# A Mamba-style mixer with a ternary FFN on 8 cores: new prologue, one weight ring, plain float32 B and C, and a new order of work in each step

## The chip, the cores and the metric

One Trainium2 chip, 8 cores, one launch, no traffic between the cores. Each core computes 128 tokens of one of four sequences and, for the state that they start from, also reads the 128 tokens before them (zeros in the first half of a sequence). The metric is the device time of the slowest core in microseconds.

## The reference

```
xn = layernorm(x)                                   # x: 4 x 256 x 512
z, xBC, dt = split(xn @ in_proj_w.T)                # 8192 | 8192 + 2*8*128 | 128
xBC = silu(causal_conv4(xBC) + conv_b)              # x: 128 heads x 64; B, C: 8 groups x 128
dt  = softplus(dt + dt_bias);  a = -exp(A_log) * dt
y   = state-space scan of (x * dt) with decay exp(cumsum a), B and C, + D * x
y   = y * silu(z);  y = y * rsqrt(mean over group(y*y) + eps) * norm_w
s   = y @ out_proj_w.T                              # 8192 -> 512
g   = silu(((silu(xn @ gate.T) * (xn @ up.T)) @ down.T))   # FF = 1792, weights -1, 0, 1 times a scale
out = x + s * g
```

## The kernel before, in words

The 8192 channels are 16 units of 512 (8 heads); two units share a group with its B and C. A software pipeline of 18 steps runs over them: step s projects unit a = s (x, and B/C when s is even), does the state-space products of unit b = s-1 and its gate, and puts unit c = s-2 out (y_transposes, y_high, y_low, put_out). An even and an odd step make a pair. Every engine has its own hand-written list of calls in the order of a step; they meet only through semaphores, so a call that waits holds all that is behind it on its engine.

Weights come as 105 items of 128 x 1024 float32 (the first, dt, half that), in the order of use: dt, then for each step bc (even steps), x0, x1, g0, g1, o0, o1. SP loads an item into one of NRAW = 7 raw buffers, ScalarE copies it rounded into one of 8 w_hi (high, L402), GpSimd subtracts to give w_lo (low, L317; the first four items VectorE, L604), and each product is three float32r products: hi x hi, hi x lo, lo x hi. SP waits for the low part of item n-7 before it loads item n.

The convolution is a first tap on ScalarE (first_tap, L413), three more on VectorE (conv, L615) and a SiLU on ScalarE (L421). The decay matrix of a group is 16 heads of exp(-relu(cum_t - cum_s)): the cumulated steps are stored to DRAM (L478), read back broadcast over the partitions (decay_rows, L264), then exponents (16 small operations, L444) and one exponential (decays, L450) on ScalarE; VectorE multiplies by the group's C-B products (decayed_gram, L630). Odd steps compute gram on TensorE (L955) and copy it (grams, L622). from_prev (L966) is the product with the 128 tokens before, from_own (L977) that with the core's own, both plain float32. VectorE then does scale_prev, add_own, add_prev, gated; add_group collects the output of a pair.

The FFN is 16 items, f = 0 to 15, one a step from step FFN_FROM = 1: eight projections (L995), then for each of four parts a transpose (L1002) and a down product (L1007). Its weights are loaded by GpSimd's queue (L329), its scale rows by SP.

The prologue is LayerNorm, transposes (L1016), the dt product (L1023), B/C of group 0, softplus (ScalarE L501 to L507), transposes of dt (L1029), sums over tokens by matmul with a triangular mask (L1034 to L1036), copies, then the store.

## Time and profile before

| what | value |
| --- | --- |
| median of 2 runs | 350.71 us (350.14 to 351.28) |
| the profiled execution, its own time | 354.0 us |
| its span on the slowest core (core 7) | 352.5 us |
| spans of the other cores | 340.3 to 349.7 us |
| TensorE, VectorE, ScalarE, GpSimd busy | 302.7, 268.2, 275.6, 262.3 us |
| moved by DMA | 78.00 MB, mean 221 GB/s |

The span is from the first to the last instruction on one core; 1.5 us of the execution lie outside it. Busy shares are means over stages with different limits, so the stages are read one by one. Matmul records overlap: their starts are read, not their lengths.

### The profile page before, as it was taken

How to read it: one execution, taken by the hardware profiler on the slowest of the kernel's cores; microseconds unless marked ns; L12 is line 12 of the kernel's file. 1: busy time of each engine (PE TensorE's matmuls, PEld its weight loads, DVE VectorE, ACT ScalarE, POOL GpSimd, SP SyncE). 2: the span in 40 equal slices, each digit the busy share in tenths (PEclk: the TensorE clock that was granted, in tenths of full speed). 3: DMA queues.
4: the chain of work that ended last, by engine and by line, in shares of the span. 5: the costliest groups of instructions: out<-in, count | busy, mean ns of one | idle time of the engine just before them, and what ended most of it. 6: DMA issues, size and time to landing. Idle time of an engine off the chain costs nothing.

```text
span 352.5 us, 7654 instructions; the slowest of 8 cores (340.3 to 352.5 us)
## 1 busy us (share of the span) xinstructions
PE 302.7 (86%) x2246; PEld 262.5 (74%) x2246; DVE 268.2 (76%) x517; ACT 275.6 (78%) x508; POOL 262.3 (74%) x133
## 2 busy tenths in 40 slices
PE   0639599799997999999998989998999899986765
PEld 0539598688895888988886969896989788873643
DVE  2633649597976879897959899888988898879673
ACT  0525799998859979898689999879988898975320
POOL 1104509997896959996997979995999599959500
PEclk9987699999998999999999999999999999999697
DMA  5976797699999995999789766967597658730000
GB/s 110 278 132 222 223 299 258 194 234 276 271 330 269 310 257 177 278 219 321 281 262 363 246 251 183 312 228 275 163 313 254 249 161 255 236 126 0 3 1 30
DMA packets 20920, 78.00 MB, mean 221 GB/s; under 512 B 2832, under 2 KB 4368, under 8 KB 19472
## 3 DMA queue, kind: packets, MB, share of 16 engines
q1 hardware_dynamic: 17856, 65.81, 61.3%
q0 software_dynamic: 1728, 11.01, 9.7%
q10 hardware_dynamic: 1296, 0.70, 1.1%
q8 instruction: 19, 0.31, 0.4%
q14 instruction: 21, 0.17, 0.2%
HBM read 77.18 MB, written 0.33 MB: 220 GB/s over the span
## 4 chain that ended last, share of the span: by engine, by line
PE 38%; DMA 19%; ACT 15%; issue 12%; DVE 7%; POOL 5%; SPq 3%; ACTq 0%; DVEq 0%; POOLq 0%
DMA w_raw<-in_w_items 18%; PE p_x L895 14%; POOL w_lo L317 5%; PE p_o L926 5%; PE p_g L912 5%; ACT w_hi L402 5%; PE p_bc L895 3%; PE p_y_own L977 3%; ACT decay L444 2%; SPq L259 2%; PE p_t L940 2%; ACT L421 2%; PE p_bc L1007 2%; PE p_t L947 1%; ACT y_hi L429 1%
## 5 line engine op out<-in xcount | busy, mean ns | idle before, releaser
L317 POOL TENSOR_TENSOR w_lo<-w_raw,w_hi 128x1024 fp32r<-128x1024 f32 x101 | 249.4, 2497 | 63.9 <-ACT w_hi L402 63.7
L402 ACT ACTIVATE w_hi<-w_raw 128x1024 fp32r<-128x1024 f32 (+1 forms) x105 | 106.8, 1053 | 21.4 <-DMA w_raw<-in_w_items 21.4
L615 DVE SCALAR_TENSOR_TENSOR x_conv<-p_x,conv_cols,x_conv 128x255 f32<-128x255 f32 (+2 forms) x192 | 77.6, 472 | 13.5 <-ACT x_conv L413 13.0
L895 PE MATMUL p_x<-xn_hi,w_hi 128*128 128x256 f32 x256 | 75.4, 295 | 4.5 <-DVE x_conv L615 4.5
L895 PE MATMUL p_x<-xn_lo,w_hi 128*128 128x256 f32 x256 | 74.1, 289 | 0.0
L895 PE MATMUL p_x<-xn_hi,w_lo 128*128 128x256 f32 x256 | 74.0, 289 | 0.0
L895 PEld LDWEIGHTS p_x<-xn_hi,w_hi 128*128 128x128 f32 x256 | 50.8, 199 | 5.4 <-issue 4.7
L630 DVE TENSOR_TENSOR decay<-decay,gram_own 128x1024 f32<-128x1024 f32 x16 | 51.4, 3213 | 0.0
L895 PEld LDWEIGHTS p_x<-xn_lo,w_hi 128*128 128x128 f32 x256 | 50.8, 199 | 0.3
L895 PEld LDWEIGHTS p_x<-xn_hi,w_lo 128*128 128x128 f32 x256 | 50.7, 198 | 0.0
L444 ACT ACTIVATE decay<-decay,cum 128x128 f32<-128x128 f32 x128 | 38.3, 392 | 2.2 <-DMA decay<-cum_rows_dram 2.2
L413 ACT ACTIVATE x_conv<-p_x,conv_bias,conv_cols 128x256 f32<-128x256 f32 x64 | 32.5, 562 | 5.2 <-PE p_x L895 5.2
L429 ACT ACTIVATE y_hi<-p_t,norm_w_cols 128x128 fp32r<-128x128 f32 x64 | 18.2, 366 | 22.6 <-PE p_t L947 22.6
L679 DVE SCALAR_TENSOR_TENSOR y_lo<-p_t,norm_w_cols,y_hi 128x128 fp32r<-128x128 f32 x64 | 17.9, 341 | 15.9 <-ACT y_hi L429 15.8
L926 PE MATMUL p_o<-w_hi,y_hi 128*128 128x512 f32 x64 | 27.5, 430 | 2.9 <-DVE y_lo L679 2.9
L940 PE MATMUL p_t<-ident,x_conv 128*128 128x128 f32 x128 | 20.0, 280 | 10.9 <-ACT x_conv L421 6.4
L912 PE MATMUL p_g<-w_hi,xn_hi 128*128 128x512 f32 x64 | 27.3, 427 | 2.2 <-POOL w_lo L317 2.2
L940 PEld LDWEIGHTS p_t<-ident,x_conv 128*128 128x128 f32 x128 | 14.9, 143 | 16.5 <-issue 15.0
L926 PE MATMUL p_o<-w_lo,y_hi 128*128 128x512 f32 x64 | 26.2, 409 | 0.0
L926 PE MATMUL p_o<-w_hi,y_lo 128*128 128x512 f32 x64 | 26.0, 407 | 0.0
L912 PE MATMUL p_g<-w_hi,xn_lo 128*128 128x512 f32 x64 | 25.6, 400 | 0.0
L912 PE MATMUL p_g<-w_lo,xn_hi 128*128 128x512 f32 x64 | 25.5, 399 | 0.0
(125 smaller groups left out, 577.5 us busy)
## 6 DMA issues: line engine op xcount, KB each, us to landing
w_raw<-in_w_items SPq DMA_DIRECT2D x104, 512.0 KB, 6.2
decay<-cum_rows_dram SPq DMA_DIRECT2D x8, 1024.0 KB, 8.8
ffn_w<-in_gate_t POOLq DMA_DIRECT2D x4, 896.0 KB, 14.0
ffn_w<-in_up_t POOLq DMA_DIRECT2D x4, 896.0 KB, 8.9
ffn_w<-in_down_t POOLq DMA_DIRECT2D x3, 1024.0 KB, 8.9
ffn_scale<-in_gate_s SPq DMA_DIRECT2D x4, 224.0 KB, 10.5
ffn_scale<-in_up_s SPq DMA_DIRECT2D x4, 224.0 KB, 11.4
x_tok<-in_x SPq DMA_DIRECT2D x2, 256.0 KB, 4.8
```

The costliest lines, as they stand in the source:

```text
L317: pool.tensor_tensor(wlo[n % NSPLIT][:, cs], raw[n % NRAW][:, cs], whi[n % NSPLIT][:, cs].bitcast(F32), ALU.subtract).then_inc(lo_pool, 1)
L402: act.activation(whi[n % NSPLIT][:, cs], raw[n % NRAW][:, cs], ACT.Copy).then_inc(w_hi_done, 1)
L413: act.activation(dst, src, ACT.Identity, scale=cw[:, col, TAPS - 1:TAPS], bias=cb[:, col:col + 1]).then_inc(tap0, 1)
L429: last = act.activation(yh[:, t, :], pt[:, t * P:(t + 1) * P], ACT.Copy, scale=nw[:, at:at + 1])
L444: last = act.activation(lm[g % 2][:, h, :], lm[g % 2][:, h, :], ACT.Relu, bias=cum[:, at:at + 1], scale=-1.0)
L615: dve.scalar_tensor_tensor(dst[:, s:], src[:, 0:n - s], cw[:, col, TAPS - 1 - s:TAPS - s], dst[:, s:], ALU.mult, ALU.add).then_inc(taps, 1)
L630: dve.tensor_tensor(part, part, gm[:, :].unsqueeze(1).broadcast_to([P, HPU, OWN]), ALU.mult).then_inc(m_done, 1)
L679: last = dve.scalar_tensor_tensor(yl[:, t, :], pt[:, t * P:(t + 1) * P], nw[:, at:at + 1], yh[:, t, :].bitcast(F32), ALU.mult, ALU.subtract)
L895: last = pe.matmul(bank[:, t * T:t * T + n], w[:, ks], a[:, k, T - n:T], start=k == 0 and m == 0, stop=k == KH - 1 and m == 2)
L912: last = pe.matmul(pg[:, :], a[:, k, own], w[:, ws], start=k == 0 and m == 0, stop=k == KH - 1 and m == 2)
L926: last = pe.matmul(po[:, :], a[:, t, :], w[:, ws], start=u % 2 == 0 and t == 0 and m == 0, stop=u % 2 == 1 and t == UT - 1 and m == 2)
L940: last = pe.transpose(pt[:, t * P:(t + 1) * P], xc[u % 2][:, t, tokens], ident[:, :])
```

## The change

- **Weights.** One ring of 15 buffers; an item's low part is written over its raw data (same place), and SP waits until the product that used item n-15 is done.
- **B and C** are no longer split: one plain float32 product of the raw item with xn in full (project_bc), 8 matmuls for 24. Their semaphores are now separate from those of x (bc_mm, x_mm and so on).
- **Prologue.** a = -exp(A_log) dt and its running sum are formed by head with a scan on VectorE before any transpose; the store of the sums to DRAM follows the first tap of B/C on ScalarE; eight heads' rows of group 0 are spread by TensorE (first_rows) and need no DRAM (FIRST_DIRECT = 8); the x projection of unit 0 begins ahead of the dt transposes; norm_w, D, the FFN's first loads and the down-scale row are loaded later.
- **FFN** items run one step later (FFN_FROM = 2), so that two fall in step 16.
- **Order.** New lists for all five engines in even steps, odd steps and the end (in the diff the indentation inside functions is cut by 12, and of the end's lists only part of VectorE's and TensorE's are kept). On VectorE the decayed gram stands ahead of gated in even steps, and right after grams, ahead of the taps, in odd steps; on TensorE gram stands between the two x halves.

```
-NRAW = 7
+NRING = 15
 NSPLIT = 8
 FFN_ITEMS = 16
-FFN_FROM = 1
+FFN_FROM = 2
+FIRST_DIRECT = 8
...
+def is_split(n):
+
+    return ITEMS[n][0] != "bc"
+
+
+SPLIT = [n for n in range(NITEMS) if is_split(n)]
+PLACE = {n: i for i, n in enumerate(SPLIT)}
...
 
-        raw = [sb(f"w_raw{n}", [P, IW]) for n in range(NRAW)]
+        with ExitStack() as same_place:
+raw_ring = [same_place.enter_context(nc.sbuf_tensor(f"w_raw{n}", [P, IW], F32)) for n in range(NRING)]
+        lo_ring = [sb(f"w_lo{n}", [P, IW], F32R) for n in range(NRING)]
...
+        def used(n):
+
+kind, u, p = ITEMS[n]
+return {"dt": (z_mm, 1), "bc": (bc_mm, u + 1), "x": (x_mm, 2 * u + p + 1),
+        "g": (g_mm, 2 * u + p + 1), "o": (out_mm, 2 * u + p + 1)}[kind]
+
...
-        if n >= NRAW:
-            wait_lo(sp, n - NRAW)
-        sp.dma_start(raw[n % NRAW][:, 0:width(n)], w_items[n, :, 0:width(n)]).then_inc(w_in[n % NRAW], 16)
+        if n >= NRING:
+            sp.wait_ge(*used(n - NRING))
+        sp.dma_start(raw(n), w_items[n, :, 0:width(n)]).then_inc(w_in[n % NRING], 16)
...
+        h0 = 0 if g else FIRST_DIRECT
+        sp.dma_start(flat(lm[g % 2][:, h0:HPG, :]),
+                     cum_dram[g * HPG + h0:(g + 1) * HPG, :].rearrange("h t -> (h t)")
                      .partition_broadcast(P)).then_inc(cum_in[g % 2], 16)
...
-    ahead = step_items(1)
-    for n in ahead[0:6]:
+    for n in step_items(1):
         weights(n)
+    sp.dma_start(d_row[:, :], d_in.partition_broadcast(P)).then_inc(row_in, 16)
+    sp.dma_start(nw[:, :], norm_w).then_inc(nw_in, 16)
     sp.wait_ge(rows_stored, 16)
     decay_rows(0)
     for s in range(1, UNITS):
-        ahead = step_items(s + 1)
+        if s == 1:
+            for n in step_items(2)[0:3]:
+                weights(n)
+            ffn_scale(0)
+            ffn_scale(1)
+        if s == 4:
+            sp.dma_start(down_row[:, :], down_s.partition_broadcast(P)).then_inc(down_row_in, 16)
...
+        ahead = step_items(s + 1)[3 if s == 1 else 0:]
...
-        if s < 2:
-            ffn_load(s)
+        if 1 <= s < 3:
+            ffn_load(s - 1)
...
         if s % 2 == 0:
+            for n in ahead[0:1]:
+                low(n)
             ffn_loads(s)
-            for n in ahead[0:6]:
+            for n in ahead[1:6]:
                 low(n)
         else:
-            for n in ahead[0:2]:
-                low(n)
             if c >= 1:
                 y_rstd(c // 2)
-            for n in ahead[2:5]:
+            for n in ahead[0:1]:
                 low(n)
             ffn_loads(s)
-            for n in ahead[5:7]:
+            for n in ahead[1:7]:
                 low(n)
...
+        if not is_split(n):
+            return
+        act.wait_ge(*loaded(n))
+        if PLACE[n] >= NSPLIT:
+            act.wait_ge(*used(SPLIT[PLACE[n] - NSPLIT]))
...
+        for h in range(0 if g else FIRST_DIRECT, HPG):
...
+    def first_exponents():
+
+        act.wait_ge(dt_done, 1)
+        act.wait_ge(rows_mm, 1)
+        for h in range(FIRST_DIRECT):
+            last = act.activation(lm[0][:, h, :], (po, pyo)[h // 4][:, h % 4 * OWN:(h % 4 + 1) * OWN], ACT.Relu,
+                                  bias=cum[:, h:h + 1], scale=-1.0)
+        last.then_inc(under, 1)
...
-    def start_decays():
+    def store_rows():
 
         act.wait_ge(rows_done, 1)
         act.dma_start(cum_dram, cum_rows[:, :]).then_inc(rows_stored, 16)
 
-        act.wait_ge(cum_done, 1)
-        act.activation(ecum[:, :], pyp[:, 0:NH], ACT.Exp).then_inc(ecum_done, 1)
-        act.activation(esuf[:, :], pyp[:, NH:2 * NH], ACT.Exp).then_inc(esuf_done, 1)
+    def start_decays():
+
+        act.wait_ge(dt_done, 1)
+        act.activation(ecum[:, :], cum, ACT.Exp).then_inc(ecum_done, 1)
+        act.wait_ge(sums_mm, 1)
+        act.activation(esuf, esuf, ACT.Exp).then_inc(esuf_done, 1)
...
+
+    a = 0
+    for n in step_items(0)[2:3]:
+        high(n)
     act.wait_ge(convp_in, 32)
-    act.wait_ge(nw_in, 16)
-
-    a = 0
     ahead = step_items(1)
-    for n in ahead[0:2]:
+    first_tap(BLOCKS * (a // 2))
+    store_rows()
+    for n in ahead[0:1]:
         high(n)
-    first_tap(BLOCKS * (a // 2))
-    for n in ahead[2:3]:
+    first_tap(block_of(a, 0))
+    for n in ahead[1:3]:
         high(n)
+    first_exponents()
     start_decays()
     for n in ahead[3:4]:
         high(n)
-    first_tap(block_of(a, 0))
-    for n in ahead[4:5]:
-        high(n)
+    silu_conv(block_of(a, 0))
     silu_conv(BLOCKS * (a // 2))
-    for n in ahead[5:6]:
-        high(n)
     first_tap(block_of(a, 1))
-    silu_conv(block_of(a, 0))
-    exponents(0)
     for s in range(1, UNITS):
         a, b, c = s, s - 1, s - 2
         ahead = step_items(s + 1)
         if s % 2 == 0:
+            first_tap(BLOCKS * (a // 2))
             y_high(c)
-            first_tap(BLOCKS * (a // 2))
             silu_conv(block_of(b, 1))
-            ffn_high(s - FFN_FROM)
             first_tap(block_of(a, 0))
-            for n in ahead[0:1]:
-                high(n)
-            first_tap(block_of(a, 1))
-            for n in ahead[1:3]:
-                high(n)
-            gate(b)
-            for n in ahead[3:5]:
+            for n in ahead[0:2]:
                 high(n)
             silu_conv(BLOCKS * (a // 2))
-            ffn_silu(s - FFN_FROM)
-            squares(c)
-            silu_conv(block_of(a, 0))
-            for n in ahead[5:6]:
+            first_tap(block_of(a, 1))
+            for n in ahead[2:3]:
                 high(n)
-            decays(s // 2)
-        else:
-            first_tap(block_of(a, 0))
-            if c >= 0:
-                y_high(c)
-            silu_conv(block_of(b, 1))
-            if c >= 0:
-                squares(c)
-            if s == 1:
-                decays(0)
-            for n in ahead[0:1]:
-                high(n)
-            first_tap(block_of(a, 1))
             ffn_high(s - FFN_FROM)
-            for n in ahead[1:4]:
+            for n in ahead[3:4]:
                 high(n)
             silu_conv(block_of(a, 0))
             for n in ahead[4:5]:
                 high(n)
+            ffn_silu(s - FFN_FROM)
+            for n in ahead[5:6]:
+                high(n)
             gate(b)
-            for n in ahead[5:7]:
+            decays(s // 2)
+            squares(c)
+        else:
+            if s == 1:
+                exponents(0)
+                decays(0)
+            ffn_silu(s - FFN_FROM)
+            first_tap(block_of(a, 0))
+            if c >= 0:
+                squares(c)
+                y_high(c)
+            silu_conv(block_of(b, 1))
+            for n in ahead[0:2]:
                 high(n)
+            first_tap(block_of(a, 1))
+            ffn_high(s - FFN_FROM)
+            for n in ahead[2:6]:
+                high(n)
+            gate(b)
+            for n in ahead[6:7]:
+                high(n)
+            silu_conv(block_of(a, 0))
             if (s + 1) // 2 < G:
                 exponents((s + 1) // 2)
-            ffn_silu(s - FFN_FROM)
 
...
-    for n in step_items(0):
+    low(0)
+    for c in range(2):
+        cs = slice(c * P, (c + 1) * P)
+        dve.tensor_copy(xf[:, :, cs], px[c][:, :].rearrange("p (k t) -> p k t", k=KH)).then_inc(full_done, 1)
+    for n in step_items(0)[0:2]:
         low(n)
...
     dve.wait_ge(dtt_done, 1)
+    dve.wait_ge(ea_done, 1)
+    dve.tensor_scalar(adt_t[:, own], dt_t[:, own], ea_col[:, 0:1], -1.0, ALU.mult, ALU.mult).then_inc(adt_done, 1)
     dve.tensor_scalar(dt_t[:, prev], dt_t[:, prev], flag[:, 0:1], None, ALU.mult).then_inc(dtt_done, 1)
+    dve.wait_ge(const_done, 5)
+    dve.wait_ge(adt_done, 1)
+    dve.tensor_tensor_scan(cum_rows[:, :], one[:, 0:1].broadcast_to([P, OWN]), adt_t[:, own], 0.0,
+                           ALU.mult, ALU.add).then_inc(rows_done, 1)
+    dve.wait_ge(dtt_done, 2)
+    dve.tensor_scalar(adt_t[:, prev], dt_t[:, prev], ea_col[:, 0:1], -1.0, ALU.mult, ALU.mult).then_inc(adt_done, 1)
+    for n in step_items(0)[2:3]:
+        low(n)
     dve.wait_ge(dt_tr, 1)
-    dve.tensor_copy(flat(dt), pt[:, 0:2 * NH]).then_inc(dt_done, 1)
-    dve.wait_ge(dt_done, 1)
-    dve.wait_ge(ea_done, 1)
-    dve.scalar_tensor_tensor(adt[:, :, :], dt[:, :, :], -1.0,
...
         if s % 2 == 0:
+            add_own(c)
             scale_prev(c)
-            add_own(c)
             add_prev(c)
+            decayed_gram(b)
             gated(c)
-            decayed_gram(b)
             y_low(c)
             conv(BLOCKS * (a // 2))
             x_dt_prev(b)
             conv(block_of(a, 0))
             x_dt_own(b)
+            if s >= FFN_FROM:
+                ffn(s - FFN_FROM)
             conv(block_of(a, 1))
             skip(b)
-            ffn(s - FFN_FROM)
         else:
             if c >= 0:
                 scale_prev(c)
                 add_own(c)
                 add_prev(c)
                 gated(c)
+            grams(b // 2)
+            decayed_gram(b)
             conv(block_of(a, 0))
-            grams(b // 2)
             if c >= 0:
                 y_low(c)
+            x_dt_prev(b)
             if c >= 1:
                 y_variance(c // 2)
-            x_dt_prev(b)
-            if s == 1:
-                decayed_gram(0)
-            if s > 1:
-                decayed_gram(b)
-            ffn(s - FFN_FROM)
+            if s >= FFN_FROM:
+                ffn(s - FFN_FROM)
             x_dt_own(b)
+            skip(b)
             conv(block_of(a, 1))
-            skip(b)
             if c >= 1:
                 add_group(c // 2)
 
     s, b, c = UNITS, UNITS - 1, UNITS - 2
+    add_own(c)
     scale_prev(c)
-    add_own(c)
     add_prev(c)
     gated(c)
     decayed_gram(b)
     y_low(c)
     x_dt_prev(b)
+    ffn(s - FFN_FROM)
     x_dt_own(b)
     skip(b)
-    ffn(s - FFN_FROM)
-
-    c = UNITS - 1
-    scale_prev(c)
+    ffn(s + 1 - FFN_FROM)
+    scale_prev(b)
+    add_own(b)
+    add_prev(b)
...
+    def project_bc(g):
+
+        at = AT["bc", g, 0]
+        pe.wait_ge(*loaded(at))
+        if g == 0:
+            pe.wait_ge(full_done, 2)
+        after(pe, f_free, 2 * g - FFN_FROM)
+        after(pe, gram_done, g)
+        for t in range(2):
+            n = CHALO if t else T
+            for k in range(KH):
+                ks = slice((t * KH + k) * P, (t * KH + k + 1) * P)
+                last = pe.matmul(pbc[:, t * T:t * T + n], raw(at)[:, ks], xf[:, k, T - n:T],
+                                 start=k == 0, stop=k == KH - 1)
+        last.then_inc(bc_mm, 1)
...
+        pe.wait_ge(rows_done, 1)
+        pe.wait_ge(adt_done, 2)
         pe.transpose(pt[:, 0:NH], dt_t[:, prev], ident[:, :])
-        pe.transpose(pt[:, NH:2 * NH], dt_t[:, own], ident[:, :]).then_inc(dt_tr, 1)
-
-    def decay_sums():
-        pe.wait_ge(adt_done, 1)
-        pe.matmul(pyo[:, 0:OWN], adt[:, 1, :], mask[:, :], start=True, stop=True).then_inc(sums_mm, 1)
-        pe.matmul(pyp[:, 0:NH], mask[:, :], adt[:, 1, :], start=True, stop=True)
-        pe.matmul(pyp[:, NH:2 * NH], later[:, :], adt[:, 0, :], start=True, stop=True).then_inc(sums_mm, 1)
+        pe.transpose(pt[:, NH:2 * NH], dt_t[:, own], ident[:, :])
+        pe.transpose(pt[:, 2 * NH:3 * NH], adt_t[:, prev], ident[:, :])
+        pe.transpose(pt[:, 3 * NH:4 * NH], cum_rows[:, :], ident[:, :]).then_inc(dt_tr, 1)
+
+    def suffix_sums():
+        pe.wait_ge(dt_done, 1)
+        pe.matmul(esuf, later[:, :], adt_prev, start=True, stop=True).then_inc(sums_mm, 1)
+
+    def first_rows():
+        pe.wait_ge(rows_done, 1)
+        for h in range(FIRST_DIRECT):
+            last = pe.matmul((po, pyo)[h // 4][:, h % 4 * OWN:(h % 4 + 1) * OWN],
+                             ident[:, h:h + 1].broadcast_to([P, P]), cum_rows[:, :], start=True, stop=True)
+        last.then_inc(rows_mm, 1)
...
     a = 0
-    project("bc", a // 2, 0)
+    project_bc(a // 2)
+    project(a, 0)
     dt_transposes()
-    decay_sums()
-    project("x", a, 0)
-    project("x", a, 1)
+    first_rows()
+    suffix_sums()
+    project(a, 1)
     for s in range(1, UNITS):
         a, b, c = s, s - 1, s - 2
         if s % 2 == 0:
-            project("bc", a // 2, 0)
-            project("x", a, 0)
+            project_bc(a // 2)
+            project(a, 0)
             y_transposes(c)
+            project(a, 1)
+            x_transposes(b, prev)
             gate(b)
-            project("x", a, 1)
-            x_transposes(b, prev)
+            x_transposes(b, own)
+            if s >= FFN_FROM:
+                ffn(s - FFN_FROM)
             put_out(c)
-            x_transposes(b, own)
             from_prev(b)
-            ffn(s - FFN_FROM)
             from_own(b)
         else:
-            project("x", a, 0)
-            project("x", a, 1)
+            project(a, 0)
+            gram(b // 2)
             if c >= 0:
                 y_transposes(c)
-            gram(b // 2)
+            project(a, 1)
             gate(b)
             x_transposes(b, prev)
-            ffn(s - FFN_FROM)
+            if s >= FFN_FROM:
+                ffn(s - FFN_FROM)
             x_transposes(b, own)
             if c >= 0:
                 put_out(c)
+            from_own(b)
             from_prev(b)
-            from_own(b)
 
     s, b, c = UNITS, UNITS - 1, UNITS - 2
-    ffn(s - FFN_FROM)
     y_transposes(c)
     gate(b)
     x_transposes(b, prev)
+    ffn(s - FFN_FROM)
     x_transposes(b, own)
+    ffn(s + 1 - FFN_FROM)
     from_prev(b)
     from_own(b)
     put_out(c)
-
-    c = UNITS - 1
-    y_transposes(c)
-    put_out(c)
+    y_transposes(b)
+    put_out(b)
```

## Rows read from the trace of the kernel before

**Rows 1.** Busy time by stretch of the span, slowest core (engines in us, instructions, granted clock, DMA share, GB/s).
```profile
core 7: us, PE busy (x) PEld busy (x) DVE busy (x) ACT busy (x) POOL busy (x), PEclk, DMA share, GB/s
0.00:30.00 30.00, 12.21 (x64) 11.38 (x65) 10.88 (x20) 7.57 (x12) 3.00 (x13) 0.90 0.80 191
...
38.00:42.00 4.00, 2.47 (x11) 2.50 (x12) 3.62 (x8) 2.12 (x5) 2.33 (x2) 0.50 1.01 320
...
84.00:118.00 34.00, 31.02 (x216) 26.27 (x216) 26.68 (x53) 28.37 (x58) 28.03 (x14) 0.95 0.98 292
...
136.00:211.00 75.00, 71.24 (x553) 62.30 (x553) 64.15 (x125) 66.86 (x125) 67.30 (x33) 1.00 0.84 268
...
247.70:284.50 36.80, 35.34 (x282) 30.72 (x279) 31.74 (x62) 33.68 (x63) 33.18 (x16) 1.00 0.72 244
```
**Rows 2.** Timeline of TensorE, first matmul of steps 2, 4, 6, 8, 10, 16 (start, us).
```profile
55.94 0.39 PE L895 MATMUL p_bc<-xn_hi,w_hi 128*128 128x256 f32 x1
...
95.21 0.39 PE L895 MATMUL p_bc<-xn_hi,w_hi 128*128 128x256 f32 x1
...
135.99 0.38 PE L895 MATMUL p_bc<-xn_hi,w_hi 128*128 128x256 f32 x1
...
172.53 0.38 PE L895 MATMUL p_bc<-xn_hi,w_hi 128*128 128x256 f32 x1
...
211.28 0.38 PE L895 MATMUL p_bc<-xn_hi,w_hi 128*128 128x256 f32 x1
...
321.46 0.50 PE L1007 MATMUL p_bc<-ffn_w,hidden_hi 128*128 128x512 f32 x1
```
**Rows 3.** The chain that ended last, even step 12 (start, us, what).
```profile
248.16 2.92 PE p_bc L895 x24
251.08 2.91 PE p_x L895 x24
253.99 0.44 PE p_t L947 x4
254.43 2.77 PE p_g L912 x12
...
260.50 2.77 PE p_o L926 x12
...
263.71 0.86 PE p_y_prev L966 x2
264.57 1.84 PE p_bc L1007 x8
266.41 1.08 PE p_y_own L977 x32
```
**Rows 4.** Timeline of VectorE, prologue and odd step 13.
```profile
27.96 0.29 DVE L749 COPY cum<-p_y_prev 128x128 f32<-128x128 f32 x1 [0.56 <-PE p_y_prev L1036]
...
39.30 1.17 DVE L754 TENSOR_TENSOR dt_prev<-dt,exp_suffix 128x128 f32<-128x128 f32 x1
...
52.14 1.21 DVE L630 TENSOR_TENSOR decay<-decay,gram_own 128x1024 f32<-128x1024 f32 x1
...
278.93 3.36 DVE L630 TENSOR_TENSOR decay<-decay,gram_own 128x1024 f32<-128x1024 f32 x1
```
**Rows 5.** Groups by form, whole span (count | busy us, mean ns | idle before).
```profile
L317 POOL TENSOR_TENSOR w_lo<-w_raw,w_hi 128x1024 fp32r<-128x1024 f32 x101 | 249.4, 2497 | 63.9 <-ACT w_hi L402 63.7
L402 ACT ACTIVATE w_hi<-w_raw 128x1024 fp32r<-128x1024 f32 x104 | 106.1, 1057 | 21.4 <-DMA w_raw<-in_w_items 21.4
```
**Rows 6.** Waits of SP's own queue (total us, times, longest).
```profile
SPq L283 <- DMA cum_rows_dram<-cum_rows: 22.1, 1, 22.1
```
**Rows 7.** The chain that ended last, prologue.
```profile
8.65 22.29 DMA w_raw<-in_w_items
```
**Rows 8.** Timeline of ScalarE, exponents of group 0.
```profile
42.37 4.79 ACT L444 ACTIVATE decay<-decay,cum 128x128 f32<-128x128 f32 x16 [2.25 <-DMA decay<-cum_rows_dram]
```
**Rows 9.** Timeline of TensorE, two idle times (in brackets) and what ended them.
```profile
39.53 0.55 PE L895 MATMUL p_x<-xn_hi,w_hi 128*128 128x256 f32 x1 [4.52 <-DVE x_conv L615]
...
327.09 1.09 PE L947 MATMUL p_t<-ident,y 128*128 128x128 f32 x4 [4.42 <-DVE y L673]
```

190 lines of the change are left out of this document (88 added, 102 removed).

## The prediction

> **What bounds the kernel now.** I read the table of stretches first, then the start of each even step on TensorE, the chain, and last the two engines whose order is written by hand around the long operations. In a late pair of steps TensorE is busy 35.34 of 36.80 us, ScalarE 33.68, GpSimd 33.18, VectorE 31.74, with DMA at 0.72 [rows 1]: four engines in order, each over 85% full, and TensorE nearest to its floor. So inside the pairs only TensorE's gaps can be won. The even steps' starts divide the 352.5 us: 55.9 before step 2; 155.3 for the four pairs 2 to 9 (38.8 each); 110.2 for the three pairs 10 to 15 (36.7 each); 31.0 from step 16 to the end [rows 2]. I treat the four parts one by one.
>
> The chain gives TensorE's work by piece: B and C projection 2.92, half an x projection 2.91, four transposes 0.44, gate 2.77, output 2.77, from_prev 0.86, down projection 1.84, from_own 1.08 [rows 3]. A late even step is one of each with a second x half and three sets of transposes, gram in the odd step being another 0.4: 2.92+5.8+1.3+5.54+0.86+1.84+1.08 = 19.3, and it takes 19.3 (248.16 to 267.49, the end of from_own): no gap. The odd step's pieces make 15.8 and it takes 17.5, so 1.7 us per pair is gap. It lies where VectorE runs the decayed gram, from 278.93 for 3.36 us [rows 4], ahead of hidden_lo and x_dt_own, for which from_own stands. In the early pairs the ring runs dry instead: between 84 and 118 us DMA is 0.98 busy at 292 GB/s and the granted clock 0.95 [rows 1].
>
> **B and C in plain float32.** It removes 8 of 104 full-size high copies (8 x 1.057 = 8.5 us of ScalarE) and 8 of 101 low parts (8 x 2.497 = 20 us of GpSimd) [rows 5]; per pair 1.06 and 2.5 us. On TensorE 24 matmuls (2.92) become 8. from_prev is the nearest plain float32 product: 512 columns in 0.86, 1.68 ns a column [rows 3]; 4 x 256 + 4 x 132 columns then take 2.6. Bounds: 2.6, and 2.92 if each of the 16 passes pays for a 128x128 weight load. I take 2.6, since from_prev's own loads are in its 0.86: -0.3 a pair. Neither ScalarE nor GpSimd ends a late pair, so their relief is worth nothing by itself; it covers the new order.
>
> **Prologue (steps 0 and 1).** Now SP queues eight items, then stands 22.1 us for the stored rows [rows 6], because the rows come out of sum matmuls after the softplus and the store stands in ScalarE's queue behind high copies that wait for slow loads: the chain has 22.29 us of weight DMA from 8.65 on [rows 7]. Between 0 and 30 us DMA is 0.80 busy at 191 GB/s [rows 1]; the change takes FFN weights, scale rows and the down-scale row (some 1.6 of 5.7 MB) out of that stretch, 7 to 8 us of transfer. Walking the new order with these durations: step sizes' product ends at 17.0 (now 16.9; its low part now waits behind xn_lo, +0.3); B/C projection to 19.9, first x half to 22.8, where TensorE now stands idle for the softplus. Softplus done at 19.7, three small VectorE operations and the scan to 21.3. The scan is not in the trace: bounds 0.29 and 1.17 us (the cheapest and the costliest 128-column operations of this stretch) [rows 4]; I take 0.4, and all of it lies beside the x half. Rows are stored from 21.1, landed at 24 in place of 35, so step 2's seven items, all within 15 slots, are queued by 30. Four transposes, eight row products (8 x 0.22 at the plain rate), suffix sum: 22.8 to 25.4, then the second x half to 28.3 and the first half of step 1 to 31.2. There ScalarE is late: three high copies, eight exponents (0.3 each, by 16 in 4.79 [rows 8]), two exponentials, a table load, two SiLUs, so first_tap of the second half stands at 32 to 33 and its taps end at 35.2; TensorE waits about 3 to 4 us for them, now 4.52 [rows 9]. After such a gap the clock is at 1.2 GHz (38 to 42 us: 0.50) [rows 1], and I charge 2 us again. Second half to 39, gate to 42, SiLU behind eight exponents, exp and two table loads at 41.2, transposes, x_dt, from_own, from_prev: step 2 at 48, against 55.94. Bounds 46 (no clock loss) and 52 (rows' round trip as long as now). Gain 8 us.
>
> **Ring of 15.** Raw 7 + low 8 become one ring of 15 used in place, so a load may run 15 items ahead of TensorE instead of 7 ahead of GpSimd; the same memory. SP now waits for matmuls (used), behind it stand decay_rows and ffn_scale. By the walk decay_rows is queued once from_own of the step before has run, 17.8 us into the pair (now 25.3), and lands 9 us later: in time for exponents at 34. Demand in an early pair is 13 items, 1.05 MB of rows, 1.8 MB of FFN weights and 0.46 of scales, 10.1 MB: 34.6 us at 292 GB/s [rows 1], under TensorE's pair. What goes is the shortage in pairs 2 to 5 (39.3 and 40.8 us a pair, against 36.5 of steps 6 and 7 [rows 2]).
>
> **New order, late pair.** I walk TensorE and fit the others. Even step: B/C 2.6, x 5.5, y_transposes 5.95, x 8.85, x_transposes 9.3, gate 12.1, transposes and FFN transposes 13.0, output 15.85, from_prev 16.7, from_own 17.8. gated(c) now stands behind the decayed gram: 0.6+0.6+0.8, 3.36, 0.6 from time 0 gives 5.4, just ahead of y_transposes at 5.5. y_high follows at 6.95, y_low 8.0, taps, x_dt_own 13.6: no gap. Odd step: x 20.7, gram 21.15, then VectorE has grams 21.65, decayed gram to 25.0, taps 27.35, y_low 28.4; x_transposes needs y_low and could go at 27.3: a gap of 1.05. After it FFN, x_dt_own 31.9, output, from_own, from_prev: 35.9. ScalarE's exponents end 2 us into the next step, but its first use there is at 2.6. So 35.9 a pair, with the gap moved, not gone: 3 x 35.9 = 107.7, now 110.2. Gain 2.5. Bounds: 34.85 (no gap) and 37.8 (VectorE enters the even step 2 us late, as it does now with add_group: then gated comes 2 us late).
>
> **Early pairs.** FFN projections (8 matmuls) make the even step 1.2 longer, the odd 0.2 shorter: 36.9, I take 37.0. The first starts with ScalarE late (exponents end 6 to 7 us into step 2): 38.5. Sum 38.5 + 3 x 37 = 149.5, now 155.3. Gain 5.8, bounds 0 and 10. GpSimd's ffn_load is moved behind one low part of 2.4 us; its weights are needed 20 us later, so nothing.
>
> **Tail.** Now the last FFN product stands first and y_transposes waits 4.42 us [rows 9], since gated comes after the last taps, add_group and three more operations. The new tail has add_group done, y_transposes 2.3 us in, gate to 5.6, decayed gram and y_low 6.4, transposes, both FFN steps inside VectorE's work, from_own 10.9, output 13.7; last transposes 14.2, y_high, y_low 16.3, output to 19.2, two VectorE operations and a 2 us store: 25 to 26. FFN one step later puts 1 us of TensorE and 1.1 us of VectorE work here; it lies beside the y_low chain; without that cover it costs 2. I take 27 against 31.0. Gain 4, bounds 0 and 6.
>
> **Sum.** 8 + 5.8 + 2.5 + 4 = 20.3: span 332.2 against 352.5, own time 333.7 against 354.0. The median of before is 3.3 us below its profiled time, so 330.5.
>
> **Rivals.** (1) The decayed gram meets an idle GpSimd. It took 1.21 us at 52.14, when GpSimd had nothing to do, and 3.36 at 278.93 beside it [rows 4]. The new order has no high copy between about 17 and 25 us of a pair, GpSimd has a twelfth less work, and may be dry by 24; then the gap of 1.05 goes in all seven pairs: 323. Against: by the walk GpSimd is busy until 24.3. The Trainium skill (SBUF — State Buffer, "SBUF: two separate sides") says that the pair of ports is locked exclusively, so an operation with two SBUF inputs waits until a GpSimd operation that reads SBUF is over; by that rule only the moment of issue counts, and the two values of the rows fit it. (2) DMA is the bound of the early pairs: at the 268 GB/s of 136 to 211 us [rows 1] the 48 MB wanted between 24 us and step 10 take 179 us, so step 10 starts at 203 and not 197.5: 336.5. For: the prologue is compressed, the bytes are not. (3) VectorE enters even steps 2 us late: seven times 1.9 = 13 us back: 344. (4) Slower: the decayed gram ahead of gated is exposed whole, 3.36 us on top of 35.9 to 37, and y_transposes, y_low, x_transposes pass it on in every pair. It decides from 20.3/7 = 2.9 us a pair; at 3.36 the result is 354, 1% slower. Against: TensorE has 5.5 us of products in front of y_transposes. (5) Plain float32 is not cheaper, or rows arrive late: prologue gains nothing, 339.
>
> **Chances.** Forecast 0.50 (326 to 334), (1) 0.12, (2) 0.16, (3) 0.10, (4) 0.04, (5) 0.08. A measurement of this kernel tells about 2% from no change. Cases up to 343.7 hold 0.90, those within 2% 0.07 (part of 3 and of 4), beyond 0.03. The range takes in (1), (2), (5) and most of (3): 322 to 343.
>
> **What the profile will show.** Step 2's first matmul near 48; SP's wait for stored rows under 12 us; B/C in 16 records of about 2.6 us in all; late pairs at 35.9 with a gap ahead of the odd step's x_transposes that y_low ends; GpSimd busy near 240; tail at 27. The prediction fails if ScalarE's queue, at over 90% of the shorter pair, makes GpSimd or TensorE wait for high copies, or if TensorE's clock falls in new gaps.

## The result and the profile after

The changed kernel takes 377.1 us (median of 12 runs, 369.1 to 380.8) where the kernel before takes 351.6 (10 runs, 349.3 to 352.8). In seven of the 12 runs some cores of one die ran at a lower granted clock than the rest and set the time; the other five have a median of 370.4 us, and the ratios and the times given below are those of such undisturbed runs. The ratio is 1.055, 95% interval 1.050 to 1.060: slower, where 330.5 us and faster were forecast. The profiled execution took 370.4 us; its slowest core, core 5, has a span of 368.8 us, and the other seven lie between 359.9 and 366.5, so the loss is on every core.

The first view is TensorE's timeline: where each even step begins, the first matmul of the B and C projection. It answers to [rows 2]. Columns are start, duration, engine, line, operation. Step 16 begins when the two `from_prev` products of the last row are over, at 341.84 (340.88 and the 0.96 that such a pair takes).

```profile
48.56 0.38 PE L941 MATMUL p_bc<-xn_full,w_raw 128*128 128x256 f32 x1
...
91.37 0.38 PE L941 MATMUL p_bc<-xn_full,w_raw 128*128 128x256 f32 x1
...
135.42 0.38 PE L941 MATMUL p_bc<-xn_full,w_raw 128*128 128x256 f32 x1
...
179.60 0.38 PE L941 MATMUL p_bc<-xn_full,w_raw 128*128 128x256 f32 x1
...
223.86 0.38 PE L941 MATMUL p_bc<-xn_full,w_raw 128*128 128x256 f32 x1
...
267.51 0.38 PE L941 MATMUL p_bc<-xn_full,w_raw 128*128 128x256 f32 x1
...
304.75 0.38 PE L941 MATMUL p_bc<-xn_full,w_raw 128*128 128x256 f32 x1
...
340.88 1.12 PE L1028 MATMUL p_y_prev<-x_dt_prev,gram_prev 128*128 128x512 f32 x2
```

The four parts of the prediction, us of the slowest core's span:

| part | before | forecast | after |
|---|---|---|---|
| to step 2 | 55.9 | 48.0 | 48.6 |
| steps 2 to 9, four pairs | 155.3 | 149.5 | 175.3 |
| steps 10 to 15, three pairs | 110.2 | 107.7 | 118.0 |
| step 16 to the end | 31.0 | 27.0 | 27.0 |
| span | 352.5 | 332.2 | 368.8 |

Prologue and tail came out as forecast, to 0.6 us. Of the 36.6 us between forecast and result 36.1 are in the pairs, and most of that in four of them: those that begin with steps 4, 6, 8 and 10 last 44.05, 44.18, 44.26 and 43.65 us, the last two pairs 37.24 and 37.09. The first takes 42.8 on this core and 36.9 to 39.1 on the seven others.

The second view is the table of stretches of core 5. It answers to [rows 1]; the columns are the same.

```profile
core 5: us, PE busy (x) PEld busy (x) DVE busy (x) ACT busy (x) POOL busy (x), PEclk, DMA share, GB/s
0.00:30.00 30.00, 17.45 (x116) 16.65 (x117) 13.68 (x29) 14.26 (x28) 8.68 (x16) 1.00 0.67 188
38.00:42.00 4.00, 4.00 (x24) 3.74 (x24) 2.76 (x6) 3.97 (x6) 0.00 (x0) 0.82 0.99 332
84.00:118.00 34.00, 27.93 (x191) 24.12 (x191) 27.71 (x46) 23.93 (x46) 25.14 (x13) 0.90 0.72 236
...
179.00:223.00 44.00, 37.96 (x273) 33.60 (x271) 34.94 (x63) 32.59 (x62) 29.61 (x16) 0.92 0.72 232
267.00:304.00 37.00, 34.90 (x269) 30.28 (x268) 29.58 (x62) 34.28 (x68) 30.16 (x15) 1.00 0.79 265
```

In the slow pair (179 to 223) no engine is full any more: DMA fell to 0.72 and 232 GB/s, TensorE stands idle for 6 of 44 us, and its granted clock is 0.92. This is a queue of waits, not a full resource. The third view, the waits of the slowest core in total (engine, line, what it waited for, us in total, times, longest), names the queue. The last three lines are one chain: `y_transposes` waits for `gated` on VectorE, `y_high` for `y_transposes`, `y_low` for `y_high`.

```profile
POOL w_lo L362 <- ACT w_hi L445: 58.3, 10, 14.1
POOL y_rstd L386 <- DVE y_var_eps L743: 54.6, 8, 7.8
ACT y_hi L476 <- PE p_t L1011: 40.5, 8, 8.8
...
PE p_t L1011 <- DVE y L726: 27.2, 5, 6.1
DVE y_lo L734 <- ACT y_hi L476: 25.9, 7, 7.0
```

The timelines of VectorE, GpSimd and TensorE around step 8 (starts 179.60) show what `gated` waits for. They answer to the decayed gram of [rows 4].

```profile
174.20 0.56 POOL L386 TENSOR_TENSOR y_rstd<-y_var_eps,minus_half 128x1 f32<-128x1 f32 x1 [7.40 <-DVE y_var_eps L743]
174.72 0.59 POOL L374 DMA_DIRECT2D ffn_w<-in_gate_t  x1
175.34 14.01 POOL L362 TENSOR_TENSOR w_lo<-w_raw,w_hi 128x1024 fp32r<-128x1024 f32 x6
...
182.22 8.22 DVE L683 TENSOR_TENSOR decay<-decay,gram_own 128x1024 f32<-128x1024 f32 x1
190.36 0.68 DVE L726 TENSOR_TENSOR y<-p_g,y 128x512 f32<-128x512 f32 x1
...
191.29 1.09 PE L1011 MATMUL p_t<-ident,y 128*128 128x128 f32 x4 [6.04 <-DVE y L726]
192.03 0.56 PE L958 MATMUL p_x<-xn_hi,w_hi 128*128 128x256 f32 x1
```

The decayed gram lasts 8.22 us, not 3.36. GpSimd's six low parts run from 175.34 to 189.35, and the decayed gram ends 1.09 us after that, which is close to its whole time beside an idle GpSimd (1.21). So VectorE was let in only when the run was over: three further low parts began while it stood. Such a wait past the next boundary between low parts is called a lockout below. The same operation in steps 4, 6 and 10 lasts 8.25 us, on all eight cores 8.21 to 8.27. TensorE idles 6.04 us and comes back at the lower clock (granted 0.54 from 192.0 to 196.9): the next matmul takes 0.56 us, and the x half behind it 4.90 us in place of 2.97. Against this stands the gap of the odd step, which is gone in these pairs. 37.0 + 6.0 + 1.9 - 1.0 makes 43.9; measured 44.2.

In the later pairs the FFN needs a weight load only in odd steps, and the picture changes:

```profile
262.39 15.13 POOL L362 TENSOR_TENSOR w_lo<-w_raw,w_hi 128x1024 fp32r<-128x1024 f32 x6
...
269.31 1.23 DVE L683 TENSOR_TENSOR decay<-decay,gram_own 128x1024 f32<-128x1024 f32 x1
...
280.04 0.59 POOL L374 DMA_DIRECT2D ffn_w<-in_down_t  x1
280.65 11.83 POOL L362 TENSOR_TENSOR w_lo<-w_raw,w_hi 128x1024 fp32r<-128x1024 f32 x5
...
289.86 3.71 DVE L683 TENSOR_TENSOR decay<-decay,gram_own 128x1024 f32<-128x1024 f32 x1
```

The run at 262.39 has no DMA issue ahead of it; the decayed gram at 269.31 gets in between its third and fourth low part and takes 1.23 us, and the run is 1.1 us longer for it. The one at 289.86 ends at 293.57, once more 1.09 after the end of the run that stands behind a DMA issue (292.48); it only costs 3.71 because it was issued 0.2 us before the end of the fourth low part of five, with one left to wait for. So a pattern stands in the trace: a GpSimd run that starts directly behind a DMA issued by GpSimd holds VectorE's two-input operation off to its end, another one only to the end of the operation at hand. The kernel before never issued its decayed gram in a run directly behind a DMA issue (17.5 us or more lay between), so its 3.36 said nothing of it.

### The profile page after: what moved, and what is told of

Read it like the earlier page. It is cut to its first block, busy times and chain, and to the rows that moved or that the text cites. A ratio compares the mean times of both kernels' runs of the same rounds, so it can differ in the third digit from the quotient of the medians.

```text
span 368.8 us, 7504 instructions; the slowest of 8 cores (359.9 to 368.8 us)
## 1 busy us (share of the span) xinstructions
PE 306.7 (83%) x2196; PEld 266.8 (72%) x2196; DVE 272.9 (74%) x518; ACT 269.0 (73%) x500; POOL 239.1 (65%) x127
## 4 chain that ended last, share of the span: by engine, by line
PE 64%; issue 17%; DVE 12%; ACT 3%; DMA 1%; DVEq 1%; POOL 0%; SPq 0%; ACTq 0%; POOLq 0%
PE p_x L958 21%; PE p_g L975 11%; PE p_o L989 9%; PE p_t L1004 4%; PE p_bc L1055 4%; PE p_y_own L1037 3%; PE p_bc L941 3%; PE p_y_prev L1028 3%; DVE x_conv L668 3%; PE p_t L1011 3%; PE p_bc L1067 2%; DMA x_tok<-in_x 1%; DVE y_lo L734 1%; DVE x_dt_own L694 1%; DVE y L726 1%
## 5 line engine op out<-in xcount | busy, mean ns | idle before, releaser
L362 POOL TENSOR_TENSOR w_lo<-w_raw,w_hi 128x1024 fp32r<-128x1024 f32 x94 | 225.5, 2428 | 58.6 <-ACT w_hi L445 58.3
L445 ACT ACTIVATE w_hi<-w_raw 128x1024 fp32r<-128x1024 f32 (+1 forms) x97 | 98.0, 1050 | 6.2 <-DMA w_raw<-in_w_items 6.2
L958 PE MATMUL p_x<-xn_hi,w_hi 128*128 128x256 f32 x256 | 79.5, 311 | 2.8 <-DVE x_conv L668 2.8
L683 DVE TENSOR_TENSOR decay<-decay,gram_own 128x1024 f32<-128x1024 f32 x16 | 55.8, 3485 | 3.6 <-ACT decay L504 2.9
L958 PEld LDWEIGHTS p_x<-xn_hi,w_hi 128*128 128x128 f32 x256 | 53.5, 209 | 3.4 <-issue 2.9
L958 PEld LDWEIGHTS p_x<-xn_lo,w_hi 128*128 128x128 f32 x256 | 53.3, 208 | 0.0
L386 POOL TENSOR_TENSOR y_rstd<-y_var_eps,minus_half 128x1 f32<-128x1 f32 x8 | 4.9, 616 | 54.6 <-DVE y_var_eps L743 54.6
L734 DVE SCALAR_TENSOR_TENSOR y_lo<-p_t,norm_w_cols,y_hi 128x128 fp32r<-128x128 f32 x64 | 17.9, 342 | 26.1 <-ACT y_hi L476 25.9
L489 ACT ACTIVATE decay<-decay,dt_by_token 128x128 f32<-128x128 f32 x120 | 35.9, 392 | 0.0
L1011 PE MATMUL p_t<-ident,y 128*128 128x128 f32 x64 | 11.6, 312 | 27.3 <-DVE y L726 27.2
L1011 PEld LDWEIGHTS p_t<-ident,y 128*128 128x128 f32 x64 | 8.3, 160 | 29.3 <-issue 29.3
L1004 PE MATMUL p_t<-ident,x_conv 128*128 128x128 f32 x128 | 19.9, 278 | 10.6 <-DVE y_lo L734 8.7
L989 PE MATMUL p_o<-w_lo,y_hi 128*128 128x512 f32 x64 | 25.8, 404 | 0.0
```

The source lines that it names most:

```text
L362: pool.tensor_tensor(lo_ring[n % NRING][:, cs], raw(n), whi[PLACE[n] % NSPLIT][:, cs].bitcast(F32), ALU.subtract).then_inc(lo_pool, 1)
L445: act.activation(whi[PLACE[n] % NSPLIT][:, cs], raw(n), ACT.Copy).then_inc(w_hi_done, 1)
L489: last = act.activation(lm[g % 2][:, h, :], lm[g % 2][:, h, :], ACT.Relu, bias=cum[:, at:at + 1], scale=-1.0)
L683: dve.tensor_tensor(part, part, gm[:, :].unsqueeze(1).broadcast_to([P, HPU, OWN]), ALU.mult).then_inc(m_done, 1)
L734: last = dve.scalar_tensor_tensor(yl[:, t, :], pt[:, t * P:(t + 1) * P], nw[:, at:at + 1], yh[:, t, :].bitcast(F32), ALU.mult, ALU.subtract)
L958: last = pe.matmul(bank[:, t * T:(t + 1) * T], w[:, ks], a[:, k, :], start=k == 0 and m == 0, stop=k == KH - 1 and m == 2)
```

## Experiments

Ratios are to the kernel before, measured beside it on the same chip (its median 351.3 to 353.4 us). The lines shown are of core 5 where no other is named. "Pair" is the time from one even step's start to the next. In the step's list of items the first of every odd step's GpSimd run is the B and C item, which now has no low part: the FFN load of the changed kernel therefore stands ahead of all six low parts of that run.

**Place of the decayed gram.** The pair of steps has `decayed_gram` ahead of `gated`; this swaps them back.

```
                         add_prev(c)
-                        decayed_gram(b)
                         gated(c)
+                        decayed_gram(b)
```

> The changed kernel with one swap: in even steps gated stands ahead of the decayed gram again. In the changed kernel the decayed gram of the even steps 4, 6, 8 and 10 lasts 8.2 us, each time until GpSimd's run of six low parts is over, and TensorE stands idle 6.07 us at y_transposes behind it. Theory A (the decayed gram is locked out by GpSimd's run, and its place ahead of gated puts that on TensorE's path): y_transposes no longer waits, the pairs 4 to 11 fall from 44.1 to 37 to 39 us, the total by 20 us or more, to 345 to 355. Theory B (something else of the early pairs, the DMA or the ring, holds them at 44 us, and y only comes last by coincidence): another wait takes its place, the pairs stay over 42 us, total over 365.

Measured: 358.0 us, 1.018 (1.012 to 1.024), against 370.4 and 1.055: 12 to 13 us back, where theory A said 20 or more; the locked pairs take 39.1 to 41.7 us, between the two theories. The operation is now issued 0.9 us later and lasts 7.46 us, so it still ends 1.09 us after the sixth low part (183.95). The seven low parts shown are these six and the first of the next step's list. That one waited for its semaphore, began 0.06 us after the sixth, and lasted 3.25 us in place of 2.4: VectorE had got in at a break of 0.06 us, in all locked steps on all eight cores. TensorE's wait for `gated` is gone in the locked steps and a wait for `y_low` ahead of `x_transposes` has come (24.1 us in total). Of the 36.6 us between forecast and result, a third come back with the place; the length is still there.

```profile
169.85 17.42 POOL L362 TENSOR_TENSOR w_lo<-w_raw,w_hi 128x1024 fp32r<-128x1024 f32 x7
...
176.97 0.69 DVE L726 TENSOR_TENSOR y<-p_g,y 128x512 f32<-128x512 f32 x1 [0.17 <-DVE y L720]
177.58 7.46 DVE L683 TENSOR_TENSOR decay<-decay,gram_own 128x1024 f32<-128x1024 f32 x1
```

**Is it the moment of issue?** In the locked steps of the changed kernel it was issued 0.13 to 0.17 us before the third low part ended. One kernel puts a tiny VectorE operation ahead of it, one puts a short power on GpSimd ahead of the run.

```
+                        dve.memset(nudge[:, s:s + 1], 0.0)
                         decayed_gram(b)
```

> The changed kernel with one tiny VectorE operation (a memset of 128x1, some 0.06 us) ahead of the decayed gram in even steps, output unchanged. In the trace the long decayed grams were issued 0.13 to 0.17 us before GpSimd began its next low part, the short ones (1.23 us) 0.06 to 0.12 us before one. Theory A1 (the moment of issue against GpSimd's boundary decides whether the lockout lasts for the run): 8.2 turns into 1.2 us in most early pairs and the total falls by 20 us or more. Theory A2 (the lockout belongs to the run of low parts behind an FFN load, whatever the moment): it stays 8.1 to 8.2 us and the total within 1%.

```
                         ffn_loads(s)
+                        pool.tensor_tensor(nudge[:, 2 * s:2 * s + 2], var_eps[:, :], minus_half[:, :], ALU.pow)
                         for n in ahead[1:7]:
```

> The changed kernel with one more GpSimd operation of some 0.6 us (a power of 128x2 into a scratch tile) ahead of the run of low parts in odd steps, output unchanged. GpSimd's boundaries come 0.6 us later against the decayed gram of the next even step, so it is issued some 0.75 us before a boundary and not 0.15. Theory A1 (phase decides): it waits for that boundary alone and lasts about 0.75 + 1.1 = 1.9 us, total 20 us or more below the changed kernel. Theory A2 (locked out for the whole run): 8.2 + 0.6 = 8.8 us, total up to 1% above it.

Measured: 373.1 us (1.063, 1.055 to 1.072) and 377.4 us (1.075, 1.069 to 1.080), the second 1.8% above the changed kernel where 1% was the most expected. The first hardly moved the phase (issued 6.9 us into the run, as before), so it tells little. The second did: issued 6.16 us into the run, 0.86 ahead of a boundary, and it lasts 8.92 us, to 194.17, which is 1.08 after the run's end at 193.09. The moment of issue within a low part isn't the cause.

```profile
177.77 0.59 POOL L375 DMA_DIRECT2D ffn_w<-in_gate_t  x1
178.39 0.72 POOL L426 TENSOR_TENSOR nudge<-var_eps,minus_half 128x2 f32<-128x2 f32 x1
179.09 14.00 POOL L363 TENSOR_TENSOR w_lo<-w_raw,w_hi 128x1024 fp32r<-128x1024 f32 x6
...
185.25 8.92 DVE L685 TENSOR_TENSOR decay<-decay,gram_own 128x1024 f32<-128x1024 f32 x1
```

**A number of operations, or the end of the run?** Each low part in two operations of 512 columns.

```
-                    cs = slice(0, width(n))
-                    pool.tensor_tensor(lo_ring[n % NRING][:, cs], raw(n),
-                                       whi[PLACE[n] % NSPLIT][:, cs].bitcast(F32), ALU.subtract).then_inc(lo_pool, 1)
+                    for half in range(2):
+                        cs = slice(half * (width(n) // 2), (half + 1) * (width(n) // 2))
+                        last = pool.tensor_tensor(lo_ring[n % NRING][:, cs], raw(n)[:, cs],
+                                                  whi[PLACE[n] % NSPLIT][:, cs].bitcast(F32), ALU.subtract)
+                    last.then_inc(lo_pool, 1)
```

> The changed kernel with each low part on GpSimd in two operations of 512 columns, so twice the boundaries in a run, same sums. If the decayed gram is locked out for as long as the run has operations waiting, it still lasts 8 us when it is caught; if it loses a fixed number of operations (three), it lasts 3 x 1.2 + 1.1 = 4.7 us at most; if phase decides, the phase is another and many of the four are short (1.2 to 2.4 us). In the two latter cases the total is 10 to 30 us below the changed kernel, GpSimd's own time going up by 94 times the fixed cost of one operation (some 0.1 us).

Measured: 384.6 us, 1.094 (1.087 to 1.101). On core 4 the decayed gram at 184.67 stands over six half operations and ends at 193.75, 1.09 after the run of twelve. Twice as many chances to change hands were not used once.

```profile
177.80 14.86 POOL L363 TENSOR_TENSOR w_lo<-w_raw,w_hi 128x512 fp32r<-128x512 f32 x12
...
184.67 9.08 DVE L685 TENSOR_TENSOR decay<-decay,gram_own 128x1024 f32<-128x1024 f32 x1
```

**A DMA issue where there was none.** Steps 12 and 14 had no long decayed gram and no load ahead of the run. This kernel issues three needless loads of 32 KB from GpSimd in steps 11, 13 and 15, waits for them at the very end, and touches nothing else.

```
                         ffn_loads(s)
+                        if s > 10:
+                            pool.dma_start(spare[:, (s - 11) // 2, :], norm_w).then_inc(spare_in, 16)
                         for n in ahead[1:7]:
```

> The changed kernel with three small loads added (32 KB, of the norm weights into a spare tile, output unchanged), issued by GpSimd directly ahead of the runs of low parts in steps 11, 13 and 15, where there is no FFN load. Theory A2: the decayed grams of steps 12 and 14, 1.23 us in the changed kernel, now last 8 us, and the late pairs rise from 37.2 to 43 to 44 us: total 10 to 18 us above the changed kernel. Theory C or one by which the early pairs' lockout has to do with their DMA traffic or VectorE's FFN scaling: they stay at 1.2 to 3.7 us, total within 1% of the changed kernel.

Measured: 385.7 us, 1.090 (1.083 to 1.096). The decayed grams of steps 12 and 14, 1.2 us in the changed kernel (once 2.0), take 8.75 to 8.83 on all eight cores, and the pair of step 12 takes 43.6 to 43.7 us in place of 37.2 to 38.9. The tail's, still 2.6 in the changed kernel, takes 5.5. Three small DMA issues make the changed kernel over 3% slower again: a DMA issue directly ahead of the run brings the lockout, and it isn't the size of the load. The lines are of core 1.

```profile
263.88 0.60 POOL L428 DMA_DIRECT2D spare<-in_norm_w  x1
264.50 14.03 POOL L364 TENSOR_TENSOR w_lo<-w_raw,w_hi 128x1024 fp32r<-128x1024 f32 x6
...
270.79 8.83 DVE L688 TENSOR_TENSOR decay<-decay,gram_own 128x1024 f32<-128x1024 f32 x1
```

**The load elsewhere.** Three places in the odd step's queue of GpSimd: ahead of the power `y_rstd`, some 7 us before the run; behind all six low parts; behind four of them, which is the one shown. (The expectations count the B and C item and say seven and five.)

```
-                        for n in ahead[0:1]:
-                            low(n)
-                        ffn_loads(s)
-                        for n in ahead[1:7]:
-                            low(n)
+                        for n in ahead[0:5]:
+                            low(n)
+                        ffn_loads(s)
+                        for n in ahead[5:7]:
+                            low(n)
```

> The changed kernel with one line moved on GpSimd: in odd steps the FFN load is issued ahead of y_rstd and of GpSimd's idle time, not directly ahead of the run of low parts. Everything else is left. Theory A2 (a run of low parts that starts right behind a DMA issued by GpSimd shuts the decayed gram out until the run is over; runs without one let it in at the next boundary): the decayed grams of steps 4, 6, 8, 10 fall from 8.2 to 1.2 to 3.6 us, y_transposes no longer wait 6.07 us, the early pairs fall from 44.1 to 37 to 38 us, span 336 to 345. Theory C (any long run whose high parts are all ready shuts it out, with or without the load): they stay at 7 to 8 us and the total within 1% of the changed kernel.

> The order of the changed kernel, with GpSimd's FFN weight load of each odd step put behind its seven low parts and not between the first and the second. Theory (a GpSimd run that starts behind a DMA issue of GpSimd shuts VectorE out until it ends): the run in which the decayed gram of steps 4, 6, 8, 10 is issued now has no DMA issue within 20 us ahead of it, so the operation lasts 3.0 us on all cores, as on core 0 of the kernel with the load ahead of the step sizes' power (span 342.0), never 7 to 8; slowest span 342 to 345, own time 343 to 346, 0.975 of before. Rival (the long waits are spread over the cores by something else and a load is only one occasion of them): some cores still show 7 us in one or two steps, slowest span 352 to 357, ratio about 1.01. Second rival: the FFN weight now comes 14 us later and the projection waits for it, over 2 us in an even step, 350.

> The order of the changed kernel, with GpSimd's FFN weight load of each odd step put behind five of its seven low parts: between the changed kernel's place (behind one, 8.2 us lockout, weights in time) and the place behind all seven (no lockout, but TensorE waited 3.3 to 6.0 us for the weights in each of four even steps). The decayed gram of the even steps is issued 7.4 us into the run, in the fourth low part, ahead of the load. Theory (the lockout needs a DMA issue of GpSimd ahead of the operations that it is queued among): 3.0 us on all cores in steps 4 to 10; the weights come 4 us earlier than behind all seven, so a wait of 0 to 2 us is left; even-step pairs of 38.5 to 40, slowest span 343 to 350, ratio 0.985. Rival (a DMA issue anywhere in the run, or ready to be issued, holds VectorE off): 7 to 8 us again and 365 to 370.

Measured: ahead, 358.6 us, 1.014 (1.003 to 1.025). Core 0 has no long decayed gram (3.00 to 3.05), pairs of 37.8 and a span of 342.0; the seven others still have 7.7 us in one or two of the steps 4 to 10 (once 5.4) and spans up to 355.6. On core 4 the same code gave both within 60 us:

```profile
164.79 14.06 POOL L362 TENSOR_TENSOR w_lo<-w_raw,w_hi 128x1024 fp32r<-128x1024 f32 x6
...
172.24 7.69 DVE L681 TENSOR_TENSOR decay<-decay,gram_own 128x1024 f32<-128x1024 f32 x1
...
208.77 15.11 POOL L362 TENSOR_TENSOR w_lo<-w_raw,w_hi 128x1024 fp32r<-128x1024 f32 x6
...
216.23 3.05 DVE L681 TENSOR_TENSOR decay<-decay,gram_own 128x1024 f32<-128x1024 f32 x1
```

Both were issued 7.45 us into the run, and the runs began 7.2 and 8.35 us after the DMA issue; core 0 had 7.2 as well and no long one. So 7 us between issue and run make the lockout rarer (11 of 32 cases here) and don't end it, and what decides then stays open.

Behind all six: 369.1 us, 1.049 (1.041 to 1.057). The lockout is gone, 2.80 to 3.06 us in all of the steps 4 to 10 on all cores, as the theory said; but the second rival took its place, larger than priced. The load shown below is issued 3.5 us before TensorE would take its weights and lands 9.4 us after its issue. TensorE waits up to 6.2 us in each of four even steps, 12 to 19 us in all by core, with the lower clock behind the wait. Core 3:

```profile
140.08 3.02 DVE L681 TENSOR_TENSOR decay<-decay,gram_own 128x1024 f32<-128x1024 f32 x1
...
147.65 0.59 POOL L374 DMA_DIRECT2D ffn_w<-in_gate_t  x1
...
157.09 0.71 PE L1053 MATMUL p_bc<-ffn_w,xn_hi 128*128 128x448 f32 x1 [5.96 <-DMA ffn_w<-in_gate_t]
```

Behind four: 347.2 us, 0.987 (0.981 to 0.994), where 0.985 was expected. The decayed gram comes ahead of the DMA issue and takes 2.7 to 3.1 us in steps 4 to 10 on all eight cores; the wait for the FFN's weights is 4.3 us on the worst of them and nothing on most. So with the new order kept, taking the lockout away brings 23 us (370.4 to 347.2). In the profiled run six cores have spans of 339.8 to 346.3; cores 4 and 5, with a granted clock of 0.902, 350. Core 7:

```profile
154.99 9.42 POOL L362 TENSOR_TENSOR w_lo<-w_raw,w_hi 128x1024 fp32r<-128x1024 f32 x4
164.36 0.60 POOL L374 DMA_DIRECT2D ffn_w<-in_gate_t  x1
164.98 5.11 POOL L362 TENSOR_TENSOR w_lo<-w_raw,w_hi 128x1024 fp32r<-128x1024 f32 x2
...
162.46 3.03 DVE L683 TENSOR_TENSOR decay<-decay,gram_own 128x1024 f32<-128x1024 f32 x1
```

**Both mended.** The same three places with `gated` ahead of the decayed gram as well.

> The changed kernel with both edits: FFN load ahead of y_rstd in odd steps, and gated ahead of the decayed gram in even steps. Theory A2: no lockout is left, and what there is of a decayed gram of 3.4 to 3.7 us stands behind gated, so it is at or below the one with the load moved alone: span 333 to 342. If the place of gated costs nothing once the lockout is gone, the two are within 1% of one another.

> As the one before, and gated stands ahead of the decayed gram in even steps. Theory: both losses of the new order are gone, the lockout and the place ahead of gated; the core without a lockout in the kernel that had the other load order and this swap had a span of 336.6, so the slowest span is 337 to 340 and the ratio 0.965. Rival (the long waits stay on some cores): 347 and 0.98, as that kernel's slowest core. The swap alone should be worth 4 to 6 us against the one before.

> As the one before, with gated ahead of the decayed gram in even steps. The decayed gram is then issued 8.3 us into the run, still in the fourth low part and ahead of the load, and lasts 2.2 us. Theory: both losses of the new order are out; the core of the kernel with the early load and this swap that had no lockout had 336.6. Slowest span 337 to 341, ratio 0.965, level with the old order on the new prologue. Rival (the wait for FFN weights stays over 3 us, as with the load behind all seven): 350 to 360.

Measured: load ahead, 347.7 us, 0.982 (0.973 to 0.990), spans 336.6 to 347.5; five cores still have a decayed gram of 6.9 us in one step or two; the two fastest (336.6 and 338.7) have none, and core 6 (344.1) has none either. Load behind all six, 372.4 us, 1.059 (1.052 to 1.066): every decayed gram of steps 4 to 10 at 1.9 to 2.2, but 25.9 us of waits for FFN weights on core 7, longest 8.6; an expectation of 0.965 missed by far. With `gated` first TensorE is ready for the FFN 12.6 us into the pair in place of 13.7, and the load is issued at 10.2 in both. Load behind four, 348.4 and 349.3 us in two runs, spans 335.4 to 347.8, where 0.965 was expected; two runs give no interval, and it can't be told from the kernel before. The decayed grams of steps 4 to 10 are at 2.1 to 2.2 on all cores, the one of step 2 at 5.6 to 6.3 on seven. Six of its cores are below 342, the slowest has 6.7 us of waits for FFN weights. The best case of the new order, then, is some 336 us on a core, and no variant of it had all eight cores there.

**The old order on the new prologue.** The step order and tail of the kernel before on all engines, `FFN_FROM = 1`; prologue, ring of 15 and plain float32 B and C stay. The lists of ScalarE, VectorE and TensorE for the steps and the tail are those of the kernel before; GpSimd's odd step is shown.

```
-FFN_FROM = 2
+FFN_FROM = 1
...
+                        for n in ahead[0:2]:
+                            low(n)
                         if c >= 1:
                             y_rstd(c // 2)
-                        for n in ahead[0:1]:
+                        for n in ahead[2:5]:
                             low(n)
                         ffn_loads(s)
-                        for n in ahead[1:7]:
+                        for n in ahead[5:7]:
                             low(n)
```

> The new order undone, the rest of the change kept: prologue, ring of 15 and plain float32 B and C as changed; every engine's list in the steps and at the end, and the first FFN step, as in the kernel before. Theory A (the whole loss comes from the new order with the lockout; the rest is the gain that was forecast): step 2 starts near 48 to 50 us in place of 55.9, the early pairs take 36.5 to 38.5, the late 36.3 to 36.8, total 335 to 343, 2 to 4% faster than before. Theory D (the ring or the plain products cost something that the order hides): total 350 or more.

Measured: 341.5 us, 0.967 (0.960 to 0.974), spans 334.4 to 340.0. Every decayed gram from step 2 on takes 1.2 or 3.1 to 3.4 us. The whole loss is the new order; all the rest of the change together gains 3.3%.

**How firm is the pattern?** The traces of all kernels here, before and changed included, on all eight cores hold 606 decayed grams that were issued in a run of low parts (or half parts) with two or more of them still to come. In 223, in six kernels, GpSimd had issued a DMA 0.6 to 1.3 us before the run: all 223 waited for the last low part of that step. In 62 the issue lay 7.2 to 9.1 us before the run: 17 waited past the next boundary, 16 of them to the last low part. In 321 it lay 9.5 us or more before it, or there was none: 307 went in at the next boundary, seven waited one part more and seven to the last. So a DMA issue directly ahead of the run brought the lockout every time, but a lockout can come without one. Core 1 of the kernel with the tiny VectorE operation, step 14, with the last DMA issue 19.6 us ahead of the run:

```profile
298.69 14.06 POOL L363 TENSOR_TENSOR w_lo<-w_raw,w_hi 128x1024 fp32r<-128x1024 f32 x6
...
305.66 8.18 DVE L684 TENSOR_TENSOR decay<-decay,gram_own 128x1024 f32<-128x1024 f32 x1
```

**The new tail alone, and a shorter ring**, each on that kernel. The first puts step 16 of the changed kernel (without its second FFN product) behind the old steps; the second has one line.

```
-NRING = 15
+NRING = 12
```

> Order of the kernel before in the steps, FFN not moved, the rest of the change kept, and the new order in step 16 alone. With the old tail step 16 to the end took 33.0 us (307.0 to 340.0); in the changed kernel 27.0 with one FFN product more. Theory of the prediction for the tail (TensorE no longer waits for gated behind the last FFN product, and the step-15 sums are done early): 26 to 28 from step 16 to the end, span 334 to 335, ratio 0.950. Rival: the short tail of the changed kernel came from what its step 15 had already done and not from step 16's order: 31 to 33, ratio 0.966 as without it.

> Order of the kernel before with the rest of the change, as in the kernel that measured 0.9665, and the ring of weights cut from 15 to 12 places. If the longer ring is what the early pairs live on (38.0, 36.8 and 38.0 us for steps 2 to 7 with DMA at 0.92 to 1.01), a load can start three items, some 6 us of transfer, later, and these pairs grow by 2 to 3 us each: span 345 to 348, ratio 0.985. If the order of SP's queue and the earlier rows did it, the ring of 12 gives the same as 15 within 0.5%: span 340, ratio 0.967.

Measured: new tail, 340.5 us, 0.968 (0.961 to 0.975), the same as without it. `y_transposes` of step 16 waits 5.64 us for `gated`, with the old tail 4.43, and the tail takes 32.5 us from the end of step 15. The short tail of the changed kernel came from what its step 15 had already done, as the rival said. Ring of 12: 339.4 us, 0.965 (0.957 to 0.973), spans 333.2 to 336.4, no worse than the ring of 15, and not at the 0.985 of the theory that the early pairs live on its length. The even steps of its slowest core start at 49.26, 85.81, 122.85, 160.80 and 196.84, so its early pairs take 36.5, 37.0, 38.0 and 36.0 us. The three last places of the ring carry nothing.

## Why the prediction was wrong

**The step that failed is the one on the new order**, in the sentence "gated(c) now stands behind the decayed gram: 0.6+0.6+0.8, 3.36, 0.6 from time 0 gives 5.4, just ahead of y_transposes at 5.5". The term 3.36 was 8.22: `gated` ended at 191.04, 11.4 us into the pair, and TensorE waited 6.04 us for it, with a slower clock behind. The sum itself is also wrong: 0.6 + 0.6 + 0.8 + 3.36 + 0.6 is 5.96 and not 5.4, so that `gated` would have come 0.5 us after `y_transposes` could start, and not 0.1 ahead of it. The bounds of that term, 1.21 and 3.36, were the two values of [rows 4], and the true one lay outside both. The rows were read as a property of the operation (beside GpSimd, or not), where its length depends on where it falls in GpSimd's queue. The DMA issue that went directly ahead of the run was in the diff.

**That move was priced by a misreading.** "GpSimd's ffn_load is moved behind one low part of 2.4 us; its weights are needed 20 us later, so nothing" is wrong for the odd step: the item in front of it is the B and C one, whose low part the same change takes away. The load moved from behind five items to ahead of every low part; from this place come the four waits of 8.2 us. It also isn't free in the other direction: behind all six it costs up to 8.6 us a step.

**Rival 4 was the right mechanism with a wrong size.** It said that the decayed gram ahead of `gated` is exposed whole, and put it at 3.36 a pair and 354 us. With 8.2 in four pairs, the clock behind the gaps and the `y_low` waits, the result is 368.8. Swapping the two back brought 12 to 13 us. Its counter-argument, "TensorE has 5.5 us of products in front of y_transposes", holds only for an operation under 2.9 us, by the walk's own terms (5.5 less 2.0 ahead of it and 0.6 for `gated`); the 3.36 of the forecast was already too long.

**The rule cited for rival 1.** The Trainium skill (SBUF — State Buffer, "SBUF: two separate sides") says that the shared port pair is an exclusive lock, which whoever starts first has "for the whole instruction". The late pairs and the load behind six or four low parts agree with the unit of one instruction: VectorE is in at the next boundary, but for 14 of the 321 cases counted above. Behind a DMA issue by GpSimd the measurement differs: the wait went over three more low parts, over six half ones, and to the last low part of the step each time (1.08 to 1.09 us after it in six kernels). The measurement decides, and "only the moment of issue counts", as the prediction drew from it, is refuted by the run with the delayed GpSimd.

**Early pairs**: forecast 149.5, measured 175.3. Of the 25.8, three locked pairs have 21.5 and the first pair 4.3 (42.8 for 38.5: its `x_transposes` stood 4.5 us for `y_low`, and the gate behind it ran at the lower clock; on the seven other cores this pair took 36.9 to 39.1, as forecast). That the early pairs can be had at about 37 is shown by the old order on the new prologue. The reason given, the longer ring, is not: 12 places did the same as 15. What did shorten them, earlier rows and queue or eight items fewer to split, was not separated.

**Late pairs**: forecast 35.9, measured 37.2 in the two without a lockout. The even step of the walk is right to 0.2 us (`y_transposes` at 5.5, end of `from_own` at 17.9 in place of 17.8). The gap ahead of the odd step's `x_transposes` is there and `y_low` ends it, as said, but at 2.01 us for 1.05:

```profile
297.09 0.63 PE L1004 MATMUL p_t<-ident,x_conv 128*128 128x128 f32 x4 [2.01 <-DVE y_lo L734]
```

The decayed gram was issued 22.35 us into the pair (forecast 21.65) and took 3.71. The third late pair, from step 10, was locked: 43.65.

**Prologue**: as walked, to about a microsecond. The scan takes 0.41 us (taken as 0.4, between 0.29 and 1.17), the B and C projection 2.5 us in 16 records (2.6), SP waits 10.6 us for the stored rows (under 12), where [rows 6] had 22.1, and TensorE waits 2.8 us for the taps of the second half (3 to 4). Step 2 starts at 48.56 (48), on the other cores at 46.4 to 50.6.

```profile
20.69 0.41 DVE L844 TENSOR_TENSOR_SCAN cum_rows<-one,a_dt_by_head 128x128 f32<-128x128 f32 x1
```
```profile
SPq L320 <- DMA cum_rows_dram<-cum_rows: 10.6, 1, 10.6
```

**Tail**: 27.0 as forecast, with a wait for `gated` of 2.9 us in it; its cause, though, was the order of step 15 and not, as argued, step 16's own.

**The other rivals.** The idle GpSimd of (1) came about, but only behind a long wait in the even step: in steps 5, 7 and 9 GpSimd had run out of work when the decayed gram was issued, it took 1.2 us (up to 1.5 on some cores), and the odd step's gap was gone; in steps 13 and 15, with no such wait ahead, it takes 3.7 to 3.9. DMA as bound (2) is not seen: 232 to 236 GB/s and 0.72 in the slow pairs, and with the old order, where nothing is locked, step 10 starts at 195.0 to 200.9 us (forecast 197.5, the rival 203). That plain float32 or the rows would bring nothing (5) is refuted by step 2's start. VectorE 2 us late (3) didn't show: the late even steps run to the walk. Of the prediction's signs of being wrong, a lower clock in new gaps did come, behind the wait for `gated`.

## What to carry to other kernels

Before a long VectorE operation with two SBUF inputs is put ahead of something that TensorE waits for, look at GpSimd's queue at that point: what stands behind its last DMA issue is the price, not the duration in the old trace. Keep GpSimd's own DMA issues behind the operations among which VectorE must get in, and not so late that their data is missed; here one place in the queue made a VectorE operation 8.2 us long, another made TensorE wait 2 to 9 us for weights, and the one between them neither on most cores. Redo the sum at the place where a walk says "just ahead": a margin of 0.1 us isn't cover even where it is right, and a term taken from two rows should be priced once with the operation's neighbours in the new order.

## What the hardware showed that was not expected

A run of GpSimd operations directly behind a DMA issued by GpSimd held VectorE's operation (128x1024, two inputs in SBUF) off until its end: 7.4 to 9.1 us in place of 1.2 to 3.1, by issues of 896 KB and of 32 KB alike, whatever the phase of issue and with operations of half the length. Other VectorE operations that were seen in such runs, those with an input in PSUM, kept their durations (0.69 us for 512 columns at 181.61, inside the locked run of step 8, and 0.69 in the late pairs). With some 7 us between the DMA issue and the run it came in one or two of four steps on seven cores and in none on the eighth, and it came in 14 of 321 cases with no issue within 9.5 us; why, no run here tells. Nor do the runs tell what in the DMA issue does it. Moving the even step's load as well, the one at 280.04, was not tried, nor was issuing GpSimd's loads from SP's queue.
